# Cross-attention and gated feed-forward on eight cores: filler stages moved between units of the softmax pipeline

### What does this kernel compute?

```python
x = x + xattn(layernorm(x), ctx, ctx, mask, Wq, Wk, Wv, Wo)   # 16 heads of 32, 154 keys
x = x + ffn(layernorm(x))

# xattn, per head:
attn = einsum('bhsk,bhtk->bhst', q, k) / sqrt(32)
attn = where(mask == 0, -inf, attn)
o = einsum('bhst,bhtk->bhsk', softmax(attn), v)
out = einsum('bsd,ed->bse', concat(o), Wo)

# ffn: two mixture-of-LoRA layers (3 experts of rank 8), 512 -> 2048 -> 512
h = relu(mole(x, W1, b1, A1, B1, R1))
out = mole(h, W2, b2, A2, B2, R2)
```

### What does the change do?

The first value projection, V(0), moves from unit 6 to unit 5, which had no stage. The value product PV(1,0) (tile 1, group 0) is cut in two: 7 matmuls stay in unit 26, 8 move to unit 27. The first turned block of x moves from unit 27 to unit 28, beside the second. No stage is added or removed, and each keeps its PSUM bank. Since the takes follow the stages by one unit, ScalarE and VectorE take V(0) in unit 6 instead of 7, PV(1,0) in unit 28 instead of 27, and X(0,0) in unit 29 instead of 28.

```diff
@@ PLAN (unit: stages)
     4: [("Q", 0, 2, WHOLE)],
-    6: [("V", 0), ("V", 1)],
+    5: [("V", 0)],
+    6: [("V", 1)],
     7: [("Q", 0, 3, 0), ("Q", 0, 3, 1)],
...
     25: [("Y", 0, 3, WHOLE)],
-    26: [("PV", 1, 0, 0), ("PV", 1, 0, 1)],
-    27: [("X", 0, 0)],
-    28: [("X", 0, 1)],
+    26: [("PV", 1, 0, 0)],
+    27: [("PV", 1, 0, 1)],
+    28: [("X", 0, 0), ("X", 0, 1)],
     29: [("PV", 1, 1, WHOLE)],
```

### Where does the old version spend its time?

The page is one execution under the profiler, slowest core; times in us unless marked ns, Lnnn a source line. Parts: engine busy times, 40 slices in busy tenths (PEclk is TensorE's granted clock), DMA queues, the critical chain, the costliest instruction groups (busy, mean ns, idle before and its releaser), DMA issues.

```text
span 355.5 us, 5982 instructions; the slowest of 8 cores (352.4 to 355.5 us)
## 1 busy us (share of the span) xinstructions
PE 338.2 (95%) x1931; PEld 292.8 (82%) x1931; DVE 266.2 (75%) x713; ACT 183.2 (52%) x509; POOL 128.4 (36%) x160
## 2 busy tenths in 40 slices
PE   5869999999999999999999999999999999999996
PEld 5758887778888777878668999899898998999874
DVE  3978789998979995468878669396585775856746
ACT  2847999999987898256734032222331333221120
POOL 9147977777764666046500400300302003000000
PEclk9889999999999999999999999999999999999999
DMA  6992707300003012106001000304004021020006
GB/s 147 256 281 68 167 14 242 114 2 0 3 1 123 1 42 78 59 1 185 2 0 29 32 2 4 119 0 124 0 2 121 2 78 44 2 64 2 0 2 236
DMA packets 14703, 23.56 MB, mean 66 GB/s; under 512 B 3568, under 2 KB 5872, under 8 KB 14192
## 3 DMA queue, kind: packets, MB, share of 16 engines
q1 hardware_dynamic: 14672, 23.17, 21.9%
HBM read 20.28 MB, written 2.10 MB: 63 GB/s over the span
## 4 chain that ended last, share of the span: by engine, by line
PE 74%; DVE 11%; DMA 4%; ACT 4%; POOL 3%; issue 2%; SPq 2%; DVEq 0%; POOLq 0%; ACTq 0%
PE banks L897 23%; PE banks L735 22%; PE banks L664 15%; DVE probs L1508 4%; DMA wk_raw<-Wk 4%; PE banks L892 3%; PE banks L577 2%; PE banks L757 2%; PE banks L587 2%; DVE pT L1338 2%; ACT probs L1127 1%; PE banks L707 1%; SPq L494 1%; DVE xrow L1686 1%; POOL wk L1845 1%
## 5 line engine op out<-in xcount | busy, mean ns | idle before, releaser
L897 PEld LDWEIGHTS banks<-w2s,hid 128*128 128x128 f32 x576 | 76.4, 189 | 2.6
L897 PE MATMUL banks<-w2s,hid 128*128 128x270 f32 x576 | 77.7, 289 | 0.0
L1228 ACT ACTIVATE hid<-hid_raw 128x512 fp32r<-128x512 f32 x32 | 20.2, 633 | 93.9 <-DVE hid_raw L1568 93.9
L1952 POOL TENSOR_TENSOR w_raw<-w_raw 128x256 f32<-128x256 f32 x28 | 24.2, 865 | 116.0 <-DMA w_raw<-Wf 114.3
L1686 DVE TENSOR_TENSOR xrow<-banks,xrow 128x540 f32<-128x540 f32 (+1 forms) x64 | 45.0, 709 | 19.1 <-PE banks L897 18.4
L1127 ACT ACTIVATE probs<-probs,neg_top 128x154 f32<-128x154 f32 x128 | 52.5, 418 | 3.1 <-DVE neg_top L1508 3.0
L735 PE MATMUL banks<-xops,w1s 128*128 128x512 f32 x210 | 53.0, 393 | 0.0
L735 PEld LDWEIGHTS banks<-xops,w1s 128*128 128x128 f32 x210 | 38.3, 188 | 7.7 <-DVE hid_raw L1568 0.5
L1508 DVE CUSTOM_DVE_ANT_0 probs<-banks,bias,rstd 128x154 f32<-128x154 f32 x128 | 40.6, 373 | 4.4 <-PE banks L577 2.9
L1906 POOL TENSOR_TENSOR normed<-probs,inv_total 128x512 f32<-128x512 f32 x32 | 33.4, 1043 | 21.9 <-DVE inv_total L1517 21.7
L577 PE MATMUL banks<-keys,qT 128*128 128x308 f32 x128 | 27.6, 326 | 4.5 <-DVE qT L1338 2.7
(11 more groups left out here) (155 smaller groups left out, 603.7 us busy)
## 6 DMA issues: line engine op xcount, KB each, us to landing
w_raw<-Wf SPq DMA_DIRECT2D x16, 512.0 KB, 4.1
out<-xrow SPq DMA_DIRECT2D x8, 256.0 KB, 2.2
wq_raw<-Wq SPq DMA_DIRECT2D x4, 256.0 KB, 12.2
wk_raw<-Wk SPq DMA_DIRECT2D x4, 256.0 KB, 11.5
xT_raw<-xT SPq DMA_DIRECT2D x4, 256.0 KB, 8.1
xrow<-x SPq DMA_DIRECT2D x4, 256.0 KB, 12.3
wv_raw<-Wv SPq DMA_DIRECT2D x1, 1024.0 KB, 15.6
xT_raw<-xT SPq DMA_DIRECT2D x1, 1024.0 KB, 5.9
```

The lines of the kernel that those rows point to most:

```text
L897: done = pe.matmul(y_place(p, t, s)[:, half, 0:DZ // 2], rows, w2(p, i, b)[:, cols], start=(i == 0 and m == 0), stop=(i == 1 and m == 2))
L1952: nc.gpsimd.tensor_tensor(own[:, to, :], own[:, one, :], own[:, two_, :], op).then_inc(w1_sums, 1)
```

### What were the times without the change?

| | before |
|---|---|
| time, median of 3 runs | 357.11 us (357.1 to 357.59) |
| span of the profiled execution, slowest core (core 5) | 355.5 us |
| spans of the 8 cores | 352.4 to 355.5 us |
| granted TensorE clock, mean by core | 0.990 to 0.995 |
| busy: PE, DVE, ACT, POOL | 338.2, 266.2, 183.2, 128.4 us |
| chain that ended last | PE 74%, DVE 11%, ACT 4%, DMA 4%, POOL 3% |

### What was predicted before the run?

TensorE runs almost without gaps, so its waits for the softmax chain and the fullness of VectorE and ScalarE were taken to count; 357.1 - 0.3 + 0.5 = 357.3 us, range 356.3 to 358.3.

### Faster or slower?

Change in run time: +0.21%.

| | before | after |
|---|---|---|
| time, median of 22 runs each, side by side | 356.74 us | 357.58 us |
| ratio, 95% interval | | 1.0021 (1.0012 to 1.0031) |
| span of the profiled execution, slowest core (core 5 in both) | 355.5 us | 355.4 us |
| busy: PE, DVE, ACT, POOL | 338.2, 266.2, 183.2, 128.4 us | 339.6, 264.9, 183.1, 129.8 us |

The ratio and its interval leave out executions in which the cores of one or both dies ran at a lower granted clock, such as one of 379.2 us after the change.

What follows compares the result with a forecast made beforehand.

Steps and rivals of the forecast that it cites:

- the sum: Whole kernel: 357.1 us, minus 0.3 at units 5 and 6, plus 0.5 at units 26 to 31, gives 357.3 us.
- The first value projection, V(0), covers the wait in unit 6.: Units 5 and 6: V(0) in unit 5 covers the loss of about 0.5 us at unit 6's stretched scores.
- The last piece of Wv costs nothing.: Unit 5: Wv's last piece, ready at 44.02 us, arrives just before V(0)'s last three products want it; no cost.
- the forecast of 0.3: Units 5 and 6: net gain 0.0 to 0.5 us, say 0.3, after most of 0.5 is given back.
- ScalarE is full, so most is given back at the wait for `pT_left` at 62.63 us.: After unit 5: ScalarE, full with unchanged work, makes TensorE wait at 62.63 us; most of 0.5 us is lost again.
- ScalarE takes the gain back: After unit 5: full ScalarE makes TensorE wait later for `pT_left`, giving back most of the 0.5 us.
- The scores of unit 28 still wait, and unit 29 starts about as before.: Units 28 and 29: scores cannot start before about 120.2 us (`neg_top`); x blocks run behind, unit 29 about as before.
- The copy of `oT` moves into ScalarE's full stretch: 0.5 us lost.: Units 27 to 31: the 0.60 us copy leaves idle time for ScalarE's gapless stretch; loss about 0.5 us.
- The case for 355.9 us.: Faster side: softmax waits at units 27 and 28, about 0.75 us each, filled and front gain kept; faster chance 0.19.

Runs made afterwards that it cites:

- the front alone: Only V(0) moved from unit 6 to unit 5, against the kernel before; ratio 0.9986 (0.9966 to 1.0007).
- the back alone: Only units 26 to 28 changed (product split, x block moved), both value projections in unit 6, against the kernel before; ratio 1.0007 (0.9991 to 1.0024).

### Why was the prediction right in its outcome and mis-sized in its terms?

**Main cause.** The change makes the kernel 0.2% slower because splitting the value product over units 26 and 27 delays ScalarE. The product ends later, so ScalarE first idles 2.17 us (the product must end before ScalarE may overwrite the probabilities it reads), and then copies the product's result, `oT`, in a stretch where it is full until TensorE waits for it. ScalarE's copy `pT_left` (the turned probabilities of the last 26 keys) of unit 27 comes 0.63 us later and TensorE's product of unit 31 comes 0.61 us later, the same on all eight cores. TensorE's stretches behind it take as long as before (36.87 to 36.93 us and 167.10 to 167.18 us in both kernels), so none of it is given back. With the split alone the stretch of TensorE from unit 26 to that product took 18.55 us against 17.95, and with 1.07 us of ScalarE's other work moved out of the full stretch 17.82 in the changed kernel and 17.76 in the kernel before: the loss shrinks from 0.61 to 0.06 us. The gain of the front, 0.37 us at most, is smaller than this loss.

**The outcome.** 357.3 us and no change beyond 0.2% were forecast; measured were 357.58 us and a ratio of 1.0021. It lies within the range, and on the slower side, as the sum said, but at the edge of "no change": the expected +0.2 us is under the measured 0.43 to 1.1 us. That 357.3 came within 0.3 us of 357.58 is in part luck: the sum started from 357.1 us for the kernel before, which took 356.74 us in the comparison.

**"The first value projection, V(0), covers the wait in unit 6."** Right, and the wait was larger than the 0.5 us put down for it. The scores of unit 6 took 0.73 us instead of 1.16, and they had also started 0.31 us later than TensorE could have gone on (1.35 us after the scores of unit 5, where V(0) now starts 1.04 us after them): 0.74 us in all.

**"The last piece of Wv costs nothing."** Wrong. It came 3.26 us after the scores of unit 5 (43.67 - 40.41), as in the kernel before (44.02 - 40.78 = 3.24), but the weight loads of V(0)'s last three products were due at 43.32 us and stood 0.40 us for it; V(0) took 3.24 us against 3.01 for V(1). From their starts to the next scores the two projections, now apart, took 3.08 and 2.85 us, 5.93 together against 5.57 in one piece. So of 0.74 us, 0.36 went back at once, and the front gains 0.37 us in its own two units. That was enough to be near the forecast of 0.3, but by another route: the forecast reached it by giving back a part of 0.5 further down.

**"ScalarE is full, so most is given back at the wait for `pT_left` at 62.63 us."** Not there: on the slowest core that wait is 0.27 us after the change against 0.28 before. From unit 7 to unit 26 most cores take 64.45 us before and after, so they keep the gain. On others part or all of it is lost, and what they have in common is a late load. ScalarE rounds a block of biases, `b1s`, in unit 5. On all 18 of the 64 profiled cores (eight kernels) that took over 64.65 us from unit 7 to unit 26, ScalarE waited 0.48 us or more for the transfer of that block; on 40 of the other 46 it did not wait for it. (Three of the 18 waited for a part of x later on, too.) Timeline of ACT, first the kernel before, core 1, then the changed kernel, core 7, whose scores of unit 5 start at 40.12 and 38.54 us:

```profile
41.94 1.06 ACT L1023 ACTIVATE b1s<-b_raw 96x1024 fp32r<-96x1024 f32 x1 [0.90 <-DMA b_raw<-Bb]
```

```profile
40.36 1.06 ACT L1024 ACTIVATE b1s<-b_raw 96x1024 fp32r<-96x1024 f32 x1 [0.91 <-DMA b_raw<-Bb]
```

The block came equally late on both, 1.82 us after the scores of unit 5, and from there to the scores of unit 26 they took 73.14 and 73.12 us: the front's gain is gone. Two cores on which ScalarE did not wait for it took 72.80 us before and 72.46 after. On core 2 of the changed kernel the way from the late block to TensorE can be followed; timeline of ACT, PE and DVE:

```profile
39.76 1.06 ACT L1024 ACTIVATE b1s<-b_raw 96x1024 fp32r<-96x1024 f32 x1 [0.71 <-DMA b_raw<-Bb]
...
45.65 0.59 ACT L1024 ACTIVATE pT_left<-banks 128x512 fp32r<-128x512 f32 x1
...
46.14 0.72 PE L578 MATMUL banks<-keys,qT 128*128 128x308 f32 x4
...
49.36 1.19 DVE L1339 TENSOR_TENSOR vals_left<-banks,vals_left 32x128 fp32r<-32x128 f32 x4 [0.21 <-ACT vals_left L1024]
...
51.91 1.15 PE L578 MATMUL banks<-keys,qT 128*128 128x308 f32 x4 [0.34 <-DVE neg_top L1509]
```

ScalarE starts `pT_left` 0.49 us ahead of TensorE's unit 7 here; on core 3, which keeps its gain, it is 1.32 us ahead (44.11 against 45.43). So the step "ScalarE takes the gain back" is right on cores where that load comes late, and wrong on the others. Averaged over the cores, the excess over 64.45 us is 0.13 us with both value projections in unit 6 (40 cores of five kernels, standard error 0.04) and 0.26 us with V(0) in unit 5 (24 cores of three, 0.09). The difference of 0.13 us is therefore uncertain by 0.10, and no run held the load's arrival fixed.

**"The scores of unit 28 still wait, and unit 29 starts about as before."** Right about the wait, nearly so about unit 29. They waited 0.44 us for VectorE (0.35 before), and the value product of unit 29 began 10.02 us after the scores of unit 26 (122.88 - 112.86), against 10.42 us before (124.03 - 113.61). The 0.40 us of that is real, but worth nothing, as TensorE then waits 1.02 us in unit 31.

**"The copy of `oT` moves into ScalarE's full stretch: 0.5 us lost."** The right mechanism, a little small: 0.48 us for the copy, and 0.14 us more because the stretch begins later.

On this the Trainium skill, "Perfetto Trace Analysis", section Optimization Strategy, says that kernels may have several regimes with a different most-contended engine in each. The trace agrees: over the whole span ScalarE is busy 52% and TensorE 96%, but from 119 to 138 us of the changed kernel, core 5, ScalarE is busy 18.94 of 19.00 us and TensorE 17.19. The Trainium skill, "ScalarE: Activation LUTs", section What ACT_TABLE_LOAD costs, puts an ACTIVATE with immediate scale and bias at 186 ns + 0.833 ns for each element of a partition, which is an estimate of 0.61 us for 512, and says that ACTIVATEs back to back overlap by about 93 ns. The trace has 0.57 to 0.60 us for such a copy and 0.48 us from its start to the next, an overlap of 0.09 to 0.12 us, so what the copy costs a full engine is the 0.48.

**The case for 355.9 us.** The forecast's own terms for the faster side, two waits of 0.75 us filled and the front's 0.3 to 0.5 us kept, add up to 355.1 to 355.3 us and not to 355.9. Of the two waits, the one at unit 29 did go (0.26 us for VectorE before, none after), and the one at unit 28 stayed.

**The sum.** By stretches the change costs +0.61 - 0.37 = +0.24 us on a core that keeps the front's gain and about +0.6 us on one that loses it; with the uncertain 0.13 for the average core it is +0.37 us. The spans of all eight cores, averaged over the compared runs of one session, go the same way: 353.49 us before (35 runs, standard error 0.06), 353.21 with the front alone (11 runs, 0.10) and 354.25 with the back alone (11 runs, 0.11), so -0.28 and +0.76 us. The whole change had 353.83 us (21 runs, 0.07) in another session, +0.34 us; but the kernel before itself took 356.74 us in the one session and 357.06 in the other, so that this figure is uncertain by some 0.3 us. The time of the slowest core moved by 0.75 us, with 0.43 as the lower end: more than the average core's 0.37, and within reach of the 0.6 of a core that loses the front's gain. Which kind of core sets the time in most executions is not shown, and what lies above 0.6 us is not explained by any row.

### What carries over to other kernels?

Filling a gap of the busiest engine with part of a product also moves the moment at which that product ends, and with it the copies out of PSUM and the release of the buffers that it reads. So before such a move, follow the helper engine (here ScalarE) to the next place where the busy engine waits for it: a copy that moves from idle time into a full stretch is paid there in full, and a gap filled upstream of that wait gains nothing. And compare stretches between landmarks on every core: the stretch of the back repeats to 0.04 us, where the times of whole runs scatter by half a microsecond and more. A stretch that does not repeat (here the one from unit 7 to unit 26, up to 1.3 us longer on some cores) has a cause of its own, which the waits of those cores show: here a late load that the helper engine waits for, and with which a gain further up is lost.

### What was not expected of the hardware and the kernel?

- Effects of the schedule do not add. Moving the block of x alone cost 0.35 us, splitting the product alone 0.60 us, both together 0.61 us, since both act through the same engine's position.
- TensorE's stretches behind the attention are the same to 0.08 us (167.10 to 167.18 us) on all 16 profiled cores of the two kernels, while the arrival at unit 5 differs by 3.4 us between cores (37.4 to 40.8 us): in six of the eight profiled executions the slowest core is the one that reached unit 5 last.
- A transfer that ScalarE waits for in unit 5 costs TensorE time from unit 7 on: 0.3 to 1.3 us on 12 of the 13 profiled cores where ScalarE waited 0.8 us or more for it.
- Giving ScalarE 1.07 us of room in its full stretch gained 0.74 us in the changed kernel and only 0.19 us in the kernel before.
